# A four-layer graph network on one core: the first layer completed group by group, other buffer places, and a finer start and end

### Which function is being tuned?

```python
for layer in (0, 1, 2, 3):
    h = maximum(layernorm(x), 0)
    x = x + layer_fn(h)
# layer 0: deg(A) = sum over a row, 1 where it is 0
#   (A / deg(A)) @ h @ W_in  +  (A.T / deg(A.T)) @ h @ W_out
# layer 1: h1 = silu(A @ h @ W1 + b1);  silu(A @ h1 @ W1 + b1)
# layer 2: S = (A + I) scaled by rsqrt(row sums + 1) on both sides; relu(S @ h @ W2 + b2)
# layer 3: the same S; relu(S @ (h @ W3) + b3)
```

### What was edited?

Layer 0 is ordered by node group `b` now: first the tiles that lie outside the finished groups and only add partial sums for later groups `d > b` (rows and columns), then 8 x (4 - b) row and as many column tiles that complete group `b` in both directions. Partial sums are copied by ScalarE for b = 0 and added by VectorE after that. The three pairs of PSUM banks take turns. The work on a finished group follows its end by fixed numbers of substeps, for each of the four groups. Raw tiles have ten places in layer 0 and fourteen in the sweeps (four in `acc`'s memory); the rings have eight places in layer 0 (two in the memory of the second set of features) and six in the sweeps. In the sweep of layer 3 VectorE adds the identity to the raw tile's diagonal block, two substeps ahead, in place of the identity products. The first norms go by four blocks, not eight, with one quarter of the features ahead of the first product, and the last group ends by halves and quarters. In the sweeps the second half of a group's finishing work comes 16 substeps after the first (8 for the first group).

```diff
-    UNITS = NG * NG
-    US = 2 * CB
     SWEEPS = 4
-    RING = 8
-    RAWS = 8
-    S0 = UNITS * US
+    TAIL = 4
+    RING = 6
+    RING0 = 8
+    RAWS = 10
+    RAWS1 = 14
+    S0 = 2 * NG * NB
...
-        acc = sb("acc", [P, NB * P])
+        acc = sb("acc", [P, 2, NG - 1, CW])
...
-        col_ps = banks[4:6]
+        run_ps = (banks[0:2], banks[2:4], banks[4:6])
         z_ps = banks[6:8]
+        quarter_ps = (z_ps[1], banks[4])
...
+        runs = []
+        seq = []
+        step_end = []
+        run_end = []
+        for b in range(NG):
+            for kind in range(2):
+                for d in range(b + 1, NG):
+                    runs.append((kind, d, b))
+                    seq += [(len(runs) - 1, kind, d, b * CB + i, i == 0, i == CB - 1) for i in range(CB)]
+                    run_end.append(len(seq) - 1)
+            runs += [(0, b, b), (1, b, b)]
+            for c in range(b, NG):
+                for kind in range(2):
+                    seq += [(len(runs) - 2 + kind, kind, b, c * CB + i, c == b and i == 0, c == NG - 1 and i == CB - 1)
+                            for i in range(CB)]
+            run_end += [len(seq) - 1 - CB, len(seq) - 1]
+            step_end.append(len(seq) - 1)
...
+        substeps = [(adj if kind else adj_t, d, k) for _, kind, d, k, _, _ in seq]
+        substeps += [(adj_t, g, k) for sweep in range(SWEEPS) for g in range(NG) for k in range(NB)]
...
+        raw_place = [n % RAWS if n < S0 else (n - S0) % RAWS1 for n in range(len(substeps))]
+        sub_place = [n % RING0 if n < S0 else (n - S0) % RING for n in range(len(substeps))]
...
+            i = raw_place[n]
+            return raw[:, i, :] if i < RAWS else acc[:, (i - RAWS) % 2, (i - RAWS) // 2, :]
...
+        def partial(kind, d, half):
+            return prod_t[:, half, :] if d == 0 else acc[:, kind, d - 1, half * GW:(half + 1) * GW]
+        def split(ring, features, n):
+            i = sub_place[n]
+            if i < RING:
+                return ring[:, i, :]
+            k = CB * (i - RING + 2)
+            return features[:, k:k + CB, :].rearrange("p b f -> p (b f)")
...
+        PLUS_AHEAD = 2
+        plus_cols = {}
+        plus_n = {}
+        for g in range(NG):
+            for b in range(CB):
+                n = n_of(SWEEPS, g, g * CB + b)
+                plus_n[n] = len(plus_cols)
+                plus_cols[n] = slice(b * P, (b + 1) * P)
...
+        LATER, LATER_FIRST = 16, 8
...
+        DRAIN = {run_end[r] + 7 - 3 * (runs[r][2] >= 2) + half: (r, half) for r in range(len(runs)) for half in range(2)}
+        ROW_WEIGHTS, ROW_ADD = {}, {}
+        COL_WEIGHTS, COL_ADD = {}, {}
+        DEGREES = {step_end[b] + (9, 9, 4, 4)[b]: b for b in range(NG)}
+        for b in range(NG):
+            for half in range(2):
+                ROW_WEIGHTS[step_end[b] + (2, 2, 2, 1)[b] + (2, 2, 1, 1)[b] * half] = (b, half)
+                ROW_ADD[step_end[b] + (11, 11, 6, 5)[b] + 2 * half] = (b, half)
+                COL_WEIGHTS[step_end[b] + (16, 16, 10, 8)[b] + (2, 2, 2, 1)[b] * half] = (b, half)
+                COL_ADD[step_end[b] + (25, 25, 13, 12)[b] + 2 * half] = (b, half)
...
+        LO = {step_end[b] + at: 2 * b + half for b, half, at in
+              ((0, 0, 41), (0, 1, 61), (1, 0, 38), (1, 1, 47), (2, 0, 23), (2, 1, 29), (3, 0, 21), (3, 1, 25))}
...
+        FIRST_STATS = {0: 1, 6: 2, 19: 3, 32: 4, 45: 5, 58: 6, 71: 7}
+        FIRST_STD = {0: 1, 10: 2, 23: 3, 36: 4, 49: 5, 62: 6, 75: 7}
+        FIRST_AFFINE = {0: 1, 11: 2, 24: 3, 37: 4, 50: 5, 63: 6, 76: 7}
+        FIRST_RELU = {1: 1, 14: 2, 27: 3, 40: 4, 53: 5, 66: 6, 79: 7}
+        FIRST_LO = {1: 1, 15: 2, 28: 3, 41: 4, 54: 5, 67: 6, 80: 7}
...
+            def load(n):
+                source, g, k = substeps[n]
+                tile = source[g, k // 2, :, k % 2, :]
+                if raw_before[n] is not None:
+                    sp.wait_ge(sub_lo, raw_before[n] + 1)
+                elif n >= S0:
+                    sp.wait_ge(z_ready, z_col(2, 1) + 1)
+                sp.dma_start(sub_raw(n), tile).then_inc(tile_in[raw_place[n]], 16)
             load_x(0)
-            for n in range(4):
-                load_tile(n)
+            load(0)
             load_x(1)
-            for n in range(4, RAWS):
-                load_tile(n)
-            for i in (2, 3):
-                load_x(i)
+            for n in range(1, RAWS):
+                load(n)
+            load_x(2)
...
+            def copy_partial(r, half):
+                kind, d, _ = runs[r]
+                act.wait_ge(sub_used, run_end[r] + 1)
+                if d == 0 and kind == 1:
+                    act.wait_ge(z_ready, z_row(0, half) + 1)
+                act.activation(partial(kind, d, half), run_ps[r % 3][half][:, :], ACT.Copy).then_inc(part_copied, 1)
...
+            act.wait_ge(tail_ready, 1)
+            act.wait_ge(z_ready, z_of(SWEEPS, NQ - 2) - 1)
+            act.activation(prod_t[:, 0, :], out_ps[(NG - 1) % 2][0][:, :], ACT.Copy).then_inc(prod_ready, 1)
+            act.wait_ge(tail_ready, 2)
+            act.wait_ge(z_ready, z_of(SWEEPS, NQ - 1) - 1)
+            for quarter in range(2):
+                cols = slice(quarter * GW // 2, (quarter + 1) * GW // 2)
+                act.activation(prod_t[:, 1, cols], out_ps[(NG - 1) % 2][1][:, cols], ACT.Copy).then_inc(prod_ready, 1)
...
+            def plus(n):
+                block = sub_raw(n)[:, plus_cols[n]]
+                if plus_n[n] == 0:
+                    dve.wait_ge(ident_made, 2)
+                dve.wait_ge(tile_in[raw_place[n]], landed[n])
+                dve.tensor_tensor(block, block, ident[:, :], ALU.add).then_inc(plus_ready, 1)
             def lo(n):
+                if n + PLUS_AHEAD in plus_cols:
+                    plus(n + PLUS_AHEAD)
...
+            def add_partial(r, half):
+                kind, d, _ = runs[r]
+                part = partial(kind, d, half)
+                dve.wait_ge(sub_used, run_end[r] + 1)
+                dve.wait_ge(part_copied, drained(len(runs) - 1)[0])
+                if drained(r)[1] > 2:
+                    dve.wait_ge(part_added, drained(r)[1] - 2 + half)
+                dve.tensor_tensor(part, run_ps[r % 3][half][:, :], part, ALU.add).then_inc(part_added, 1)
...
+            z_out(SWEEPS, NQ - 2)
+            for quarter in range(2):
+                zi = z_of(SWEEPS, NQ - 1)
+                blocks = slice(GB * NQ - GB + 2 * quarter, GB * NQ - GB + 2 * quarter + 2)
+                cols = slice(quarter * GW // 2, (quarter + 1) * GW // 2)
+                dve.wait_ge(z_ready, zi + 1 + quarter)
+                if quarter == 0:
+                    dve.wait_ge(x_upd, 3 * NQ - 1)
+                for b in (2 * quarter, 2 * quarter + 1):
+                    ins = dve.scalar_tensor_tensor(out=zt[:, b * D:(b + 1) * D], in0=quarter_ps[quarter][:, b * D:(b + 1) * D],
+                                                   scalar=d_isqrt[:, GB * NQ - GB + b:GB * NQ - GB + b + 1],
+                                                   in1=b_sb[:, B_OF[SWEEPS], :], op0=ALU.mult, op1=ALU.add)
+                ins.then_inc(zt_ready, 1)
+                dve.wait_ge(zt_ready, zi - 16 + 1 + quarter)
+                dve.scalar_tensor_tensor(out=x_sb[:, blocks, :], in0=zt[:, cols].rearrange("p (b f) -> p b f", b=2),
+                                         scalar=0.0, in1=x_sb[:, blocks, :], op0=ALU.max, op1=ALU.add).then_inc(x_upd, 1)
...
+            def tail_products(n, hi_w, lo_w, bank, half, stop):
+                cols = slice(half * GW, (half + 1) * GW)
+                pe.wait_ge(sub_hi, n + 1)
+                for weights in (hi_w, lo_w):
+                    pe.matmul(bank[half][:, :], weights, sub_hi_of(n)[:, cols], start=False, stop=False)
+                pe.wait_ge(sub_lo, n + 1)
+                last = pe.matmul(bank[half][:, :], hi_w, sub_lo_of(n)[:, cols], start=False, stop=stop)
+                if stop:
+                    last.then_inc(tail_ready, 1)
...
+            for n in range(S0):
+                r, _, _, k, first, last = seq[n]
+                if first and r >= 3:
+                    copied, added = drained(r - 3)
+                    pe.wait_ge(part_copied, copied)
+                    if added:
+                        pe.wait_ge(part_added, added)
+                if n <= step_end[0] and k % GB == 0:
+                    pe.wait_ge(h_ready, k // GB + 1)
+                products(n, h_hi[0][:, k, :], h_lo[0][:, k, :], run_ps[r % 3], first, last)
...
-                        if sweep >= 3 and s == AT_OWN:
+                        if sweep == 3 and s == AT_OWN:
...
+                for s in range(NS - TAIL, NS):
+                    tail_products(n_of(SWEEPS, NG - 1, s), hi_set[:, s, :], lo_set[:, s, :], bank, half, s == NS - 1)
+                    if half == 1 and s == NS - TAIL // 2 - 1:
+                        finish(SWEEPS, NG - 1, 0)
+            for quarter in range(2):
+                finish_quarter(quarter)
```

(161 more changed lines are left out.)

222 lines of the change are left out of this document (63 added, 159 removed).

### Where does the old version spend its time?

One profiled execution on the slowest core, in us unless ns is written; L12 is line 12 of the kernel. 1 busy time (PEld: TensorE's weight loads), 2 busy tenths in 40 slices (PEclk: granted clock), 3 DMA queues, 4 the chain that ended last, 5 costly groups with the idle time before them and its releaser, 6 DMA issues.

```text
span 1151.8 us, 14790 instructions
## 1 busy us (share of the span) xinstructions
PE 1120.3 (97%) x5120; PEld 919.1 (80%) x5120; DVE 1046.6 (91%) x1419; ACT 909.1 (79%) x1265; POOL 48.0 (4%) x40
## 2 busy tenths in 40 slices
PE   4999999999999899999999999999999999999997
PEld 3778888888876678888888887888888888888886
DVE  5999989989899999987988999999999999998985
ACT  6888897887777868787887787888777788776772
POOL 0000000000000000000000211201112111000000
PEclk9999999999999999999999999999999999999999
DMA  9999999999988889999999999999999999998984
GB/s 348 339 337 394 391 410 377 352 407 381 341 301 304 300 282 400 401 381 362 396 346 381 312 383 332 369 379 340 376 340 358 379 327 376 353 394 331 401 330 171
DMA packets 113546, 408.36 MB, mean 355 GB/s; under 512 B 12608, under 2 KB 13632, under 8 KB 113472
## 3 DMA queue, kind: packets, MB, share of 16 engines
q1 hardware_dynamic: 113472, 407.42, 95.1%
HBM read 405.27 MB, written 2.10 MB: 354 GB/s over the span
## 4 chain that ended last, share of the span: by engine, by line
PE 83%; DVE 10%; ACT 4%; issue 2%; DMA 0%; ACTq 0%; DVEq 0%
PE bank L604 52%; PE bank L608 27%; DVE a_lo L385 6%; PE bank L615 3%; ACT a_hi L270 3%; PE bank L636 1%; ACT act_raw L294 1%; DVE x_sb L482 1%; DVE h_lo L408 1%; DVE zt L390 1%; DVE stats L415 0%; ACT a_hi L268 0%; DMA x_sb<-in_x_dram 0%; DVE zt L394 0%; DVE mv L419 0%
## 5 line engine op out<-in xcount | busy, mean ns | idle before, releaser
L385 DVE TENSOR_TENSOR a_lo<-raw,a_hi 128x1024 fp32r<-128x1024 f32 x768 | 898.3, 1219 | 64.7 <-ACT a_hi L268 49.9
L268 ACT ACTIVATE a_hi<-raw 128x1024 fp32r<-128x1024 f32 x512 | 520.6, 1054 | 81.1 <-DMA raw<-in_adj_t_dram 65.5
L604 PE MATMUL bank<-a_hi,h_hi 128*128 128x512 f32 x1536 | 480.0, 394 | 14.6 <-ACT a_hi L270 14.5
L608 PE MATMUL bank<-a_lo,h_hi 128*128 128x512 f32 x1536 | 479.1, 393 | 9.3 <-DVE a_lo L385 7.7
L604 PE MATMUL bank<-a_hi,h_lo 128*128 128x512 f32 x1536 | 474.6, 390 | 0.0
L608 PEld LDWEIGHTS bank<-a_lo,h_hi 128*128 128x128 f32 x1536 | 285.0, 188 | 85.8 <-DVE a_lo L385 28.6
L604 PEld LDWEIGHTS bank<-a_hi,h_hi 128*128 128x128 f32 x1536 | 284.2, 188 | 72.7 <-DVE h_lo L408 14.5
L604 PEld LDWEIGHTS bank<-a_hi,h_lo 128*128 128x128 f32 x1536 | 288.9, 188 | 61.4
L270 ACT ACTIVATE a_hi<-raw 128x1024 fp32r<-128x1024 f32 x256 | 269.7, 1055 | 29.4 <-DMA raw<-in_adj_dram 8.5
L303 ACT ACTIVATE act_raw<-x_sb,lnbias,lnscale 128x128 f32<-128x128 f32 x96 | 39.7, 484 | 47.0 <-DVE lnbias L443 47.0
L252 POOL TENSOR_TENSOR std<-mv,eps_sb 128x4 f32<-128x4 f32 x16 | 17.4, 1088 | 931.6 <-DVE mv L419 931.6
(11 more groups left out here) (50 smaller groups left out, 183.4 us busy)
## 6 DMA issues: line engine op xcount, KB each, us to landing
raw<-in_adj_t_dram SPq DMA_DIRECT2D x640, 512.0 KB, 6.5
raw<-in_adj_dram SPq DMA_DIRECT2D x128, 512.0 KB, 6.3
x_sb<-in_x_dram SPq DMA_DIRECT2D x4, 512.0 KB, 10.5
out_dram<-x_sb SPq DMA_DIRECT2D x8, 256.0 KB, 7.0
w_sb<-in_L_gnn_W_dram SPq DMA_DIRECT2D x3, 64.0 KB, 11.3
b_sb<-in_L_gnn_b_dram SPq DMA_DIRECT2D x3, 64.0 KB, 8.1
w_sb<-in_L_gnn_W_in_dram SPq DMA_DIRECT2D x1, 64.0 KB, 12.3
w_sb<-in_L_gnn_W_out_dram SPq DMA_DIRECT2D x1, 64.0 KB, 12.3
```

The costliest lines, as they stand in the source:

```text
L268: act.activation(sub(a_hi, n), sub_raw(n), ACT.Copy).then_inc(sub_hi, 1)
L385: dve.tensor_tensor(sub(a_lo, n), sub_raw(n), sub(a_hi, n).bitcast(F32), ALU.subtract).then_inc(sub_lo, 1)
L604: pe.matmul(bank[half][:, :], weights, hi_a[:, half * GW:(half + 1) * GW], start=start and weights is hi_w, stop=False)
L608: last = pe.matmul(bank[half][:, :], hi_w, lo_a[:, half * GW:(half + 1) * GW], start=False, stop=stop)
```

### How fast was the old version?

| what | value |
|---|---|
| time, median of 3 | 1154.41 us (1153.81 to 1154.59) |
| the profiled execution's own time | 1153.61 us |
| its span | 1151.8 us |
| busy: PE, DVE, ACT | 1120.3, 1046.6, 909.1 us |
| chain that ended last: PE, DVE, ACT | 83%, 10%, 4% |
| granted TensorE clock | 0.999 of full |
| read from HBM | 405.27 MB; queue q1's packets took 95.1% of 16 engines' span |
| products recorded, 15 to 80 us | 251 |
| products recorded, 330 to 450 us | 509 (112 of them small ones of the weight product, line 615) |
| eight small products of the weight product in a row | 1.17 us |

### Faster or slower?

Faster: a run takes 1.9% less time than it did.

The changed kernel took 1132.11 us (median of 5 runs, 1130.93 to 1133.97) against 1153.81 us of the kernel before, run beside it: ratio 0.9814, 95% interval 0.9803 to 0.9825, that is 21.7 us less. The profiled execution has a span of 1131.3 us, 20.5 us shorter than before's.

A forecast was written before the change was run, and what follows sets the result against it. TensorE was taken to bound the kernel, busy throughout from about 85 us to the last pass's end save one stretch. The terms summed to 1154.4 - 8 - 7 - 7 - 3 + 2 = 1131 us; forecast 1132 us, range 1123 to 1144.

The forecast's parts named there:

- the ramp: First 85 us: an earlier first product and less waiting of ScalarE for the square root should together save 8 us.
- the ring: Sweeps: a ring of six takes about 2.7 us of lead and may return 2 us of stalls.
- A first product 4 us sooner: Start: statistics of four blocks and one relu instead of two ahead of the first product should start it 4 us sooner.
- Freeing most of 8 us of stalls in the ramp: To 85 us: the root, four substeps behind its statistics, should free most of 8 us; 8 us taken with the sooner start.
- Seven us from spreading layer 0's finishing work: Middle, 330 to 450 us: spreading the finishing by group should return about half of TensorE's idle time, 7 us.
- Seven us for the identity products: Pass 4: four groups of sixteen identity products go, saving 7 us; 32 small additions should fit in VectorE's idle time.
- Three us at the end: After the last substep: overlapping copy, product, scaling and addition by halves and quarters should save 3 us.
- The strongest way to slower: TensorE waits about 1.5 us more at each of 16 group ends, the start gains nothing: 1161 us; chance of slower 0.05.

### Why was the prediction right?

1132 us were forecast with a range of 1123 to 1144, and 1132.11 us measured. The measured 21.7 us have one main cause: TensorE was the engine that set the pace (busy for 1120.3 of 1151.8 us), and the change took work and stalls out of its list. The largest share is the stalls of layer 0's last quarter. In the kernel before, all four row groups and the last column group were finished there and just behind. Substeps 193 to 288 now take 148.2 us, not 155.8, and the gain depends in part on where the finishing work stands: with one group's norm and split moved 20 substeps later, into that stretch, and nothing else changed, the kernel took 1135.64 us, and 3.4 us of the gain were lost between substeps 240 and 272. The other 4.3 us of the 7.7 stayed in that kernel; no run parts the new order of tiles from the earlier finishing that it allows, and up to 2 us of them can be the two extra raw places.

The direction and the main mechanism were right, but two of the steps missed by 2 us or more (the ramp and the ring), and that the forecast came so close is partly luck. Three terms fell short of the forecast, by 4.4, 1.5 and 0.8 us, and two came out better, by 0.7 and 3.6 us.

- *A first product 4 us sooner.* It started 4.3 us sooner (10.25 us against 14.5).
- *Freeing most of 8 us of stalls in the ramp, the first 85 us; with the sooner start 8 us were put down.* This step failed. From substep 1 to 48 TensorE took 72.5 us before and 72.1 us after, so with the sooner start the ramp gave 4.7 us and not 8. Another 0.9 us went between substeps 128 and 160, whose cause stays open; by substep 192 3.6 us were left. The wait of the square root did shrink, from 7.5 to 2.0 us. In its place came a wait of ScalarE for tile 10 (the eleventh), 3.6 us long until 26.9 us: the queue that issues transfers spent 9.29 to 17.45 us on eight loads of weights and biases that stood ahead of that tile. With these put behind tile 48, substep 48 ended 4.1 us sooner and the kernel took 1129.56 us. The prediction looked at ScalarE's list and not at the issuing queue's. The Trainium skill, "Trainium Kernel Development and Optimization", under "Key Constraints", says that issuing from several engines saves only the sequencer's issue time; here that time, 8.2 us for eight loads, stood ahead of a needed tile. No run here issues from a second engine.
- *Seven us from spreading layer 0's finishing work.* 7.7 us in the traces. The term was to be half of the idle time between 330 and 450 us, 120 us less 106 of work. The 106 came out by luck: 397 wide products and 112 small ones at 0.146 us were counted, while the trace has 432 wide and 72 small ones there, and a small one in a row takes 0.111 us. VectorE was dense in the last 40 substeps, as foreseen (49.4 of 50 us between 330 and 380 us), and just behind them (58.1 of 60 us to 440 us): of 9.7 us gained up to substep 256, 2.0 were returned by 288, where TensorE waited on a_lo. About 2 us of this term are the two extra raw places of layer 0: with eight places the kernel took 1134.41 us and lost 2.1 us between substeps 240 and 272. The prediction had said that TensorE would hardly feel them. In the passes, the four sweeps behind layer 0, that was so: fourteen places against eight made no difference over 0.1 us in passes 1 to 3.
- *Seven us for the identity products, with room on VectorE for the additions.* 5.5 us in the traces, and 4.8 us by the clock when the products were put back (1136.94 us). Three groups return 1.85 us each. The first returns nothing: its additions fall in the first 8 substeps of the pass, beside the norm and split of the group before. VectorE, busy for 29.7 of the next 30 us, couldn't make up for them, and ten to twenty substeps later TensorE waits on a_lo for as long as the products had taken.
- *Three us at the end.* 2.2 us; with the old end put back, 1.8 us by the trace and 1.4 us by the median (1133.48 us). The serial part after the last wide product shrank by 3.1 us, but 0.9 us of small products moved ahead of that product, which the term had left out. On the last store: the Trainium skill, "DMA: Bandwidth & Descriptors", under "Anatomy of one DMA — SWDGE (gpsimd) path", gives about 2.0 us of fixed time for a transfer issued from GpSimd. The stores here are issued from SyncE; from VectorE's last addition to the end of the span it was 2.4 us before (256 KB) and 2.1 us after (128 KB), so halving the store shortened it by only 0.3 us.
- *A ring of six costs 2 us of stalls.* Mis-sized, and with a term missing. The ring cost 0.8 us: with order and start changed but eight raw places, the old spacing, the old identity products and the old end, substeps 384 to 576 took 279.8 us against 278.9 us before. The new spacing of the finishing work in the passes, 16 substeps between the halves and not 8, gave 2.4 us back (277.4 us against 279.8, both with eight places), and the prediction had no term for it. It took TensorE to be busy throughout the passes; by the products' prices about 3.5 of the 278.9 us were stalls that could go. Passes 1 to 3 so gained 1.6 us in place of losing 2.

The strongest way to slower, 1.5 us more at each of 16 group ends, is not there. After substep 288 the stalls after, against before, are larger in two groups only: by 0.7 us in the first group of pass 3 (substeps 513 to 544), and by 1.8 us in the first group of pass 4.

### What carries over to other kernels?

When one engine sets the pace, add up its list and its stalls by stretch; work that helpers do at a group's end can cost time where another group's end is near, and here the same work moved 20 substeps cost 3.4 us. Replacing a matrix product by an addition on another engine returned its time here only in stretches where that engine had room. When a ramp is shortened, read the issuing queue's own list as well: small loads that aren't needed for another 100 us can stand ahead of the tile that is.

### What did the runs show of the hardware?

- Eight loads of 64 KB held the issuing queue for 8.2 us (9.29 to 17.45 us); the first took 0.43 us to issue, the fifth 2.86 us, the three of the biases 3.24 us together. The same eight, issued later behind tile 48, held it for 4.5 us (66.77 to 71.31 us). Why the start is dearer stays open.
- Once under way the kernels repeat closely: from substep 288 to 640 the changed kernel and five of its variants (all but the one with the old spacing) took 507.7 us each, within 0.06 us, while substep 80 ended up to 1.7 us apart among four kernels with the same start.
- A small addition on VectorE can show up in TensorE's time long after it: eight additions of 0.28 us from 935 to 946 us, VectorE then busy for 29.7 of 30 us, and TensorE's stalls between 965 and 978 us.
